# Attention and quantised feed-forward on eight cores: where the first residuals land, where the sums of W_proj's pairs are kept, and which engine's queue begins the bulk transfers

## What was changed

There are three parts. First, `xr1` (residuals of the first pass) and `xr` (of the second) are placed so that `xr` of the first three row groups lie in the buffers of the chunks 60 to 62, and SyncE loads each as soon as the store out of that buffer has landed; the fourth follows behind the last chunk's. `pass1_done` is gone from all three engines. Second, `qo` grows from 9 to 11 places of 512: the first block of a pair has places that alternate (6 and 10, or 8 and 10), its two combinations are stored at once under semaphores of their own, and only the second block waits for the store of the pair before (now five combinations). Third, ScalarE begins the loads of the ring and of the residuals and the stores of `wfq` and `wpq`, between its evictions; SyncE keeps the transposes and the first eight pieces of W_proj. The order of the seven products is the same, their places in `wpq` are numbered anew.

```diff
-    qo = sb1("qo", [128, 9 * 512], BF16)
-    loraN0 = sb1("loraN0", [128, D], BF16)
+    qo = sb1("qo", [128, 11 * 512], BF16)
+    loraN0 = qo[:, 8 * 512:10 * 512]
...
+    xr1 = [sb1(f"xr1_{i}", [128, D], F32) for i in range(4)]     # behind WoT, was last
...
+    xr = [sb2(f"xr{i}", [128, D], F32) for i in range(4)]        # behind piece, was last
+    bpb = sb2("bpb", [128, D], F32)
...
-    def pass1_done(e):
-        e.wait_ge(p_wo, 2 * NCH)
-        e.wait_ge(v_ring, 2 * NJ + NB)
-        e.wait_ge(g_x1, NCH)
-        for i in range(4):
-            e.wait_ge(d_x1[i], 4 * NCH)
-        quantised(e)
...
     # sync_prog
-                if s == 2:
-                    sp_x(e, c)
...
         for q in range(4, 6):
             load_piece(e, q)
+        e.dma_start(out=bpb[:], in_=bproj_d.broadcast_to([128, D])).then_inc(d_bp, 16)
+        for gr in range(3):
+            load_xr(e, gr)
         e.wait_ge(p_wo, 2 * NCH)
         for q in range(6, NPC):
             load_piece(e, q)
+        load_xr(e, 3)
...
+    def act_loads(e, n):
+        for j in wmax_at(n - 1):
+            load_ring(e, j + NRING)
+        for j in jobs_at(n - 2):
             r0, c0, m = weight_rows(j)
             if m == 0:
                 e.wait_ge(v_q, j + 1)
                 e.dma_start(out=wfq_d[...], in_=qo[...]).then_inc(d_qs[j % 2], 16)
-            elif j % 2 == 1:
-                k = (j - 32) // 2
-                e.wait_ge(v_cq, NCB * (k + 1))
-                e.dma_start(out=wpq_d[...], in_=qo[:, 512:8 * 512]...).then_inc(d_qs[0], 16)
-            sp_ring(e, NJ + NB + j + NRING)
+            else:
+                k, odd = (j - 32) // 2, j % 2
...
+                e.wait_ge(v_cq, NCB * k + (NCB if odd else 1))
+                if odd:
+                    e.dma_start(out=dst[:, 2:7, :], in_=src[:, 1:6, :]).then_inc(d_qs[0], 16)
+                else:
+                    b = 6 + 2 * (k % 2)
+                    e.dma_start(out=dst[:, 0:2, :], in_=src[:, b:b + 2, :]).then_inc(d_qe[k % 2], 16)
+            load_ring(e, NJ + NB + j + NRING)
...
     def load_xr(e, gr):
         if gr >= 4:
             e.wait_ge(d_y[gr % 4], 16 * (gr // 4))
+        else:
+            e.wait_ge(d_x1[gr], 4 * NCH)
...
     # dve_block, jobs of W_proj
-            if odd == 0:
+            b = 6 + 2 * (k % 2)
+            if odd:
                 e.wait_ge(d_qs[0], 16 * (16 + k))
                 e.wait_ge(d_qs[1], 16 * 16)
-            dst = halves(qo[:])[:, 0:3:2, :] if odd else halves(qo[:])[:, 1:9:7, :]
+            elif k >= 2:
+                e.wait_ge(d_qe[k % 2], 16 * (k // 2))
+            else:
+                e.wait_ge(p_lo, NJ // 2)
+            dst = halves(qo[:])[:, 0:2, :] if odd else halves(qo[:])[:, b:11:10 - b, :]
...
     # scalar_prog: behind every slot n of the first pass
             act_slot(e, n)
+            act_loads(e, n)
...
             act_slot(e, n + 3)
+            if c < NCH:
+                load_x(e, c)
+            act_loads(e, n + 3)
...
-            if t == 0:
-                pass1_done(e)
-                e.dma_start(out=bpb[:], in_=bproj_d.broadcast_to([128, D])).then_inc(d_bp, 16)
-                for gr in range(CPT):
-                    load_xr(e, gr)
```

More of the change, by code:

```diff
@@ L41 @@
 PRODUCTS = [
[L42 to L45, removed]
+    (4, [(0, 1, 1), (1, 1, 1)]),
+    (5, [(0, 0, 1), (1, 0, 1)]),
+    (2, [(0, 1, 1), (0, 0, -1)]),
+    (3, [(0, 0, 1), (1, 1, 1)]),
     (6, [(0, 0, 1)]),
     (0, [(1, 0, 1), (1, 1, -1)]),
-    (5, [(1, 1, 1)]),
+    (1, [(1, 1, 1)]),
 ]
@@ L140, in build_program @@
     d_xr, d_x1, d_ring, d_qs = sems("d_xr", 4), sems("d_x1", 4), sems("d_ring", NRING), sems("d_qs", 2)
-    d_kT, d_oT = sems("d_kT", 2), sems("d_oT", 2)
+    d_kT, d_oT, d_qe = sems("d_kT", 2), sems("d_oT", 2), sems("d_qe", 2)
     d_wf, d_pc, d_bp, d_x1T, d_xb = (sems("d_wf", 4), sems("d_pc", NPC), sem("d_bp"),
@@ L194, in build_program @@
     sTm_sb = sb1("sTm_sb", [128, D], BF16)
-    mask4 = sb1("mask4_s", [128, 512], BF16)
     ksum = sb1("ksum", [128, 2 * CPT * H], F32)
-    pad1 = sb1("pad1", [128, 352], BF16)
+    pad1 = sb1("pad1", [128, 864], BF16)
     WoT = sb1("WoT", [128, 8 * D], BF16)
-    loraN = [loraN0, sb1("loraN1", [128, D], BF16)]
+    xr1 = [sb1(f"xr1_{i}", [128, D], F32) for i in range(4)]
+    loraN = [loraN0, sb1("loraN1", [128, D], BF16)[:]]
     identf = sb1("identf_s", [128, 128], F32)
@@ L209, in build_program @@
     osq_sb = sb1("osq_sb", [128, D], BF16)
+    mask4 = sb1("mask4_s", [128, 512], BF16)
     ap_sb = [sb1(f"ap{i}", [128, D], BF16) for i in range(2)]
@@ L218, in build_program @@
     R1 = lambda k, c: rows1[:, 4 * k + c % 4:4 * k + c % 4 + 1]
-    xr1 = [sb1(f"xr1_{i}", [128, D], F32) for i in range(4)]
     pS = s1.enter_context(nc.psum_tensor("pS", [128, 1024], F32))
@@ L243, in build_program @@
     rows2 = sb2("rows2", [128, 36], F32)
-    xr = [sb2(f"xr{i}", [128, D], F32) for i in range(4)]
-    bpb = sb2("bpb", [128, D], F32)
     R2 = lambda k, gr: rows2[:, 4 * k + gr % 4:4 * k + gr % 4 + 1]
@@ L306, in quantised @@
         e.wait_ge(d_qs[1], 4 * NJ)
+        for i in range(2):
+            e.wait_ge(d_qe[i], 2 * NJ)
     def upd_no(t, p, s, u):
@@ L410, in sp_jobs @@
             for r in range(NRING):
-                sp_ring(e, r)
-        for j in wmax_at(n):
-            sp_ring(e, j + NRING)
+                load_ring(e, r)
         if n == SC_C:
             for i in range(NB):
-                sp_ring(e, NJ + i + NRING)
-        for j in jobs_at(n - 1):
+                load_ring(e, NJ + i + NRING)
+    def act_loads(e, n):
+        for j in wmax_at(n - 1):
+            load_ring(e, j + NRING)
+        for j in jobs_at(n - 2):
             r0, c0, m = weight_rows(j)
@@ L422, in sp_jobs, with load_ring @@
                             in_=qo[:, j % 2 * 1024:j % 2 * 1024 + 1024]).then_inc(d_qs[j % 2], 16)
-            elif j % 2 == 1:
-                k = (j - 32) // 2
-                e.wait_ge(v_cq, NCB * (k + 1))
[L426 to L429, removed]
-            sp_ring(e, NJ + NB + j + NRING)
-    def sp_ring(e, r):
+            else:
+                k, odd = (j - 32) // 2, j % 2
+                dst = wpq_d[:, k // (KH // 2), :, k % (KH // 2) * 512:
+                            k % (KH // 2) * 512 + 512].transpose([1, 0, 2])
+                src = qo[:].rearrange("p (m x) -> p m x", x=512)
+                e.wait_ge(v_cq, NCB * k + (NCB if odd else 1))
[5 more added lines that the diff above has]
+            load_ring(e, NJ + NB + j + NRING)
+    def load_ring(e, r):
         if r >= 2 * NJ + NB:
@@ L455, in sp_oT, with load_x @@
                               in_=ap_sb[c % 2][:]).then_inc(d_oT[c % 2], 16)
-    def sp_x(e, c):
+    def load_x(e, c):
         if c >= 4:
@@ L977, in dve_block @@
         if j >= 32:
-            sums = ([(3, 1, 2, OP.add), (4, 8, 2, OP.subtract), (5, 0, 1, OP.subtract),
-                     (7, 0, 2, OP.add)] if odd else [(6, 1, 8, OP.add)])
+            sums = ([(2, b, 1, OP.add), (3, 10, 1, OP.subtract), (4, 0, b, OP.subtract),
+                     (5, 0, 1, OP.add)] if odd else [(b + 1, b, 10, OP.add)])
             for out, a, b, op in sums:
@@ L1241, in scalar_prog @@
             act_slot(e, n)
+            act_loads(e, n)
             act_slot(e, n + 1)
+            act_loads(e, n + 1)
             if 0 <= c - 2:
@@ L1245, in scalar_prog @@
             act_slot(e, n + 2)
+            act_loads(e, n + 2)
             if c < NCH:
@@ L1253, in scalar_prog @@
                 act_sr(e, c)
+            act_loads(e, n + 4)
             act_slot(e, n + 5)
+            act_loads(e, n + 5)
         for t in range(NT1):
```

## The program it belongs to

```
q, k, v = x Wq^T, x Wk^T, x Wv^T            # 8 heads of 128, chunks of 64 rows
o_t = q_t state + tril(q_t k_t^T) v_t ;  state += k_t^T v_t
o   = rmsnorm(o / max(|q . cumsum(k)|, 1)) * norm_w
x1  = layernorm(x + o Wo^T)
Wq8 = clip(round(W / s), -128, 127) * s,    s = max|W| / 127
h   = gelu(x1 Wfc8^T + b_fc + 2 (x1 A_fc^T) B_fc^T)
y   = layernorm(x1 + h Wproj8^T + b_proj + 2 (h A_proj^T) B_proj^T)
```

## Baseline

| | |
|---|---|
| median of 3 runs (lowest to highest) | 2814.31 us (2804.72 to 2817.25) |
| the profiled execution, its time | 2818.91 us |
| its span, slowest of 8 cores | 2817.4 us (the cores: 2780.2 to 2817.4) |
| TensorE busy | 2723.8 us, 97% |
| VectorE, ScalarE, GpSimd busy | 46%, 34%, 17% |
| DMA share of the first 14 of 40 slices | 0.8 to 0.9 and more |

### Profiler output for the unedited kernel

How to read it: one execution, slowest core, us unless ns; L and a number is a source line. 1 busy time by engine, 2 the same in 40 slices (tenths; PEclk the granted TensorE clock), 3 DMA queues, 4 the chain that set the end, 5 groups by cost and what they waited for, 6 DMA issues and landing times.

```text
span 2817.4 us, 41384 instructions; the slowest of 8 cores (2780.2 to 2817.4 us)
## 1 busy us (share of the span) xinstructions
PE 2723.8 (97%) x13958; PEld 1282.3 (46%) x13958; DVE 1303.8 (46%) x2364; ACT 967.8 (34%) x1619; POOL 475.7 (17%) x437
## 2 busy tenths in 40 slices
PE   6999999999989889979999999999999999999998
PEld 2545554444444445434444444444444444444443
DVE  2677876766667765342242143143234134134134
ACT  2333333333333234522422422432432432432341
POOL 1211112333222222111110110110110110110110
PEclk9999999999999999989999999999999999999999
DMA  9999988989999997695585595495586576577453
GB/s 179 193 216 214 237 209 162 219 209 197 198 204 204 200 194 205 199 301 150 184 277 153 168 294 156 155 292 170 157 271 184 160 254 205 156 237 226 154 203 120
DMA packets 337469, 568.00 MB, mean 202 GB/s; under 512 B 213024, under 2 KB 249120, under 8 KB 308032
## 3 DMA queue, kind: packets, MB, share of 16 engines
q1 hardware_dynamic: 262160, 221.70, 33.5%
q10 hardware_dynamic: 31968, 229.39, 25.0%
q0 software_dynamic: 43136, 114.27, 17.2%
HBM read 464.08 MB, written 106.95 MB: 203 GB/s over the span
## 4 chain that ended last, share of the span: by engine, by line
PE 88%; DMA 6%; DVE 3%; issue 1%; SPq 1%; ACT 0%; POOL 0%; DVEq 0%; ACTq 0%; POOLq 0%
PE pB L811 30%; PE pB L800 26%; PE pR L626 13%; PE pR L631 7%; PE pR L684 7%; DMA wpq<-qo 4%; PE pR L811 2%; PE pA L672 1%; PE pA L669 1%; PE pS L660 1%; PE pA L643 1%; DVE qo L973 1%; PE pS L717 1%; DMA wq_lo<-wqT 1%; DMA x1s<-xr 1%
## 5 line engine op out<-in xcount | busy, mean ns | idle before, releaser
L811 PE MATMUL pB<-x_fm,WfcT 128*128 128x512 bf16 x3856 | 834.9, 379 | 0.0
L811 PEld LDWEIGHTS pB<-x_fm,WfcT 128*128 128x128 bf16 x3856 | 377.3, 98 | 455.0
L800 PE MATMUL pB<-piece,cb 128*128 128x512 bf16 x2560 | 556.9, 380 | 18.2 <-DVE cb L996 18.2
L1150 ACT ACTIVATE h_sb<-pB,bfc_sb,svm 128x512 bf16<-128x512 f32 x482 | 368.2, 777 | 364.9 <-PE pB L811 364.4
L996 DVE TENSOR_TENSOR cb<-h_sb 128x4096 bf16<-128x4096 bf16 x80 | 181.3, 2284 | 672.4 <-ACT h_sb L1150 672.4
L1010 DVE SCALAR_TENSOR_TENSOR xr<-pB,svm,xr 128x512 f32<-128x512 f32 x384 | 272.2, 746 | 270.9 <-PE pB L800 244.2
L800 PEld LDWEIGHTS pB<-piece,cb 128*128 128x128 bf16 x2560 | 250.8, 98 | 321.7 <-issue 20.8
L1205 ACT ACTIVATE junk<-xr 128x1024 bf16<-128x1024 f32 x62 | 65.5, 1057 | 701.1 <-PE pB L800 664.4
L626 PE MATMUL pR<-x_fm,WqT 128*128 128x512 bf16 x1024 | 248.2, 394 | 25.4 <-ACT WqT L1234 25.4
L604 POOL DMA_DIRECT2D y<-xr x63 | 34.5, 548 | 1334.4 <-DVE xr L1030 1321.8
L684 PE MATMUL pR<-WoT,o2f 128*128 128x512 bf16 x1024 | 246.8, 385 | 9.3 <-DMA o2f<-ap 8.6
(11 more groups left out here) (98 smaller groups left out, 2069.0 us busy)
## 6 DMA issues: line engine op xcount, KB each, us to landing
piece<-wpq ACTq DMA_DIRECT2D x216, 1024.0 KB, 7.2
xr<-x SPq DMA_DIRECT2D x64, 512.0 KB, 7.4
wst<-wfcT SPq DMA_DIRECT2D x64, 512.0 KB, 6.3
x1s<-xr POOLq DMA_DIRECT2D x64, 512.0 KB, 6.8
wst<-wprojT SPq DMA_DIRECT2D x64, 512.0 KB, 6.2
y<-xr POOLq DMA_DIRECT2D x63, 512.0 KB, 4.3
xr<-x1s SPq DMA_DIRECT2D x60, 512.0 KB, 7.3
x1b<-x1s POOLq DMA_DIRECT2D x16, 1024.0 KB, 9.0
```

The lines of the kernel that those rows point to most:

```text
L800: return e.matmul(pM(p, s)[:], a, w[:, k % 8 * 512:k % 8 * 512 + 512], start=(k == 0), stop=(k == KH - 1))
L811: mm = e.matmul(ph, WfcT[fc // 8][:, dc * 1024 + fc % 8 * 128:dc * 1024 + fc % 8 * 128 + 128], x1_fm[:, dc * T1:(dc + 1) * T1], start=(dc ...
L1150: e.activation(h_sb[:, fc * T1:(fc + 1) * T1], ph, AF.Gelu, bias=bfc_sb[:, fc:fc + 1], scale=svm[:, 0:1]).then_inc(a_g, 1)
```

## Measured

Run time went up by 3.1%.

The changed kernel takes 2904.05 us (median of four runs, 2891.42 to 3164.02) against 2815.78 us for the kernel before in the same session. Single executions of any of these kernels can be several per cent longer, with some cores at a lower clock; the ratios leave those out. The ratio is 1.0312, with a 95% interval of 1.0251 to 1.0373. It is slower by 3.1%, where 0.9% faster was forecast. In the profiled execution seven of the eight cores lose about 50 to 100 us (spans 2854 to 2906 us); core 0 has a span of 2794.1 us.

A forecast was written before the change was run, and what follows sets the result against it. TensorE was taken to bound the kernel, idle for only 93.6 of 2817.4 us. The terms 17 + 3 + 8 + 2 - 5 = 25 us gave 2789 us, between 2770 and 2811 us; faster by over 0.5% with chance 0.73.

The forecast's parts named there:

- The transposes, alone in their queue, should come no later: Transposes left in SyncE's queue once ScalarE begins the bulk: claimed to land no later, with no us in the sum.
- granted clock: TensorE's clock: some 3 us back from a steadier engine in the pair stage, 2 us between the passes (clock 0.83).
- The "5 us" for ScalarE's waits in order: Cost of ScalarE waiting for VectorE before each ring load and store, 128 times, between evictions freeing TensorE's banks: 5 us.
- The rival that the prediction priced at 2835 us: VectorE lags, ScalarE stands behind it, evictions come late: 0.4 us per 128 issues, 51 us; any slower result had chance 0.09.
- 17 of 23 us: W_proj pair stage: 17 of TensorE's 23.0 us wait before the low-rank products gone, through alternating places.
- 8 of 18.2 us: Between the passes: 8 of TensorE's 18.2 us wait gone, through one load for four, one addition and fewer updates.
- the estimated 7: Between the passes, behind the last chunk's store: one load estimated at 7 us, where four took 10.47 us.
- The sum of the two gains, 30 us before ScalarE's share: Pair stage (17 us and 3 us of clock) plus between the passes (8 us and 2 us of clock), before 5 us cost.
- 25 were forecast: The two TensorE waits without clock: 17 us in the pair stage and 8 us between the passes.

## Looking back

### Why the prediction was wrong

The main cause of the slowdown is the third part of the change: in the attention pass the bulk transfers (weight blocks, residuals, quantised weights) went into ScalarE's hardware DMA queue while the transposes stayed in SyncE's. With that part alone undone the kernel took 0.9908 of the time before, against 1.0312 with it. Both the transposes and the weight blocks landed late, and TensorE waited for the transposes and for VectorE, which waited for the blocks. The second queue goes with this loss, and ScalarE's waits do not. This table has, for the slowest core of each kernel, TensorE's busy time from 100 to 1000 us and the DMA rate there, and behind them the time as a ratio to the kernel before:

| kernel | TensorE busy of 900 us | GB/s | ratio |
|---|---|---|---|
| before: bulk and transposes in SyncE's queue | 867.3 | 205 | 1 |
| the change | 825.5 | 193 | 1.0312 |
| the change, bulk in SyncE's queue again | 873.3 | 208 | 0.9908 |
| the same, and ScalarE with all its new waits and a copy behind each | 864.4 | 208 | 0.9904 |
| the change, transposes in ScalarE's queue too | 866.5 | 205 | 1.0198 |
| the kernel before, bulk in ScalarE's queue | 816.3 | 190 | 1.0264 |

The four kernels with bulk and transposes in one queue keep 864 to 873 us busy, the two with two queues 816 to 825. The means of the eight cores say the same: 869, 879, 879 and 867 us against 834 and 823. GpSimd's queue runs beside them in all six. That the fifth kernel is still at 1.0198 has other reasons: ScalarE, with 128 transposes more to begin (some 215 us), now comes late itself, and TensorE waits for it for 10.3 us from 100 to 1150 us, against 0.2 us in the changed kernel; a part of its loss is not explained.

Point by point:

- "The transposes, alone in their queue, should come no later" is the step that failed, and its size alone would turn the sign: the forecast 2789 us and 38.5 us more are 2828. TensorE's wait for the transposed output, as the mean of the eight cores' totals, was 8.5 us before and 47.0 us after; with the bulk back in SyncE's queue it was 12.1 us, and with everything in ScalarE's 13.1 us. The prediction took the order in a queue for the only thing that delays a transfer. It left out that the engines behind both queues are the same and were nearly full: the DMA share before was 0.86 to 1.00 in this pass. The packets themselves got longer: 256-byte packets of the transposes took 32 ns in the mean before and 47 ns after (100 to 1050 us, slowest cores), with the same median of 18 ns.
- The sum also had no term for the bulk transfers themselves, as if they were no slower in their new queue. VectorE, which takes the maximum of each weight block in order with its attention work, waited for blocks for 9.0 us from 100 to 500 us before and for 41.8 after (8.7 with the bulk back in SyncE's queue, 15.5 with everything in ScalarE's; means of the cores). TensorE's wait for the bank that VectorE frees rose with it, from 8.1 to 19.5 us over the run.
- On two cores TensorE also waited for 44.6 and 29.3 us for the transpose of the second pass's input, and for this no term stood either. TensorE's granted clock from 100 to 1000 us, which the forecast had rising, went from 0.982 to 0.968 (means of the cores).
- The Trainium skill has this in "DMA: Bandwidth & Descriptors", section "Issuing engines are not separate DMA queues": transfers from any issuing engine run on the same 16 DMA engines and interleave, so that a second issuer saves only the time of the issue. By that rule the third part could have gained almost nothing, and the trace agrees in that nothing was gained. The measured loss goes beyond it: the rate fell from 205 to 193 GB/s.
- The "5 us" for ScalarE's waits in order were too high if anything, although the DMAs that ScalarE had to begin were 253 and not 128 (some 113 us of issuing on the slowest core): with every one of those waits and a copy behind each, and no bulk in its queue, the kernel took 0.9904 of the time before, the same as without them. The rival that the prediction priced at 2835 us (evictions held up behind VectorE) gave the right side of the outcome for the wrong reason: in the changed kernel TensorE waited for ScalarE for 0.2 us from 100 to 1150 us.
- The stage in which W_proj's blocks are rounded in pairs was forecast to give back 17 of 23 us, as the first block of a pair no longer waits for the store before. With parts one and two alone (the new places of the residuals and the split stores, without the move to ScalarE's queue), the wait for VectorE's rounding is 8.8 us in the mean of the eight cores against 21.7 us before, 13 us less; on the slowest core it stayed at 20.3 us. Right in direction, and 17 was too high by 4 us. In the changed kernel most of it was lost again (18.7 us left).
- Between the passes 8 of 18.2 us were forecast to go. Measured was 10.4 us left on the slowest core, and 8.8 against 14.0 us in the mean of the cores, with the bulk on either engine: two thirds of the forecast by the mean. One load and one addition (2.35 us) replaced four of each, though the one load took 24.89 us and not the estimated 7, as ScalarE began pieces of W_proj at 1280 us (eight from there on, 1 MB each), SyncE two more just ahead of it and the transpose of `x1b` behind it at 1283.5 us; it was made up for by a store of 3.33 instead of 16.07 us. With the bulk on SyncE the one load took 10.12 us, so it was no shorter than the 10.47 us before.
- The sum of the two gains, 30 us before ScalarE's share, was near the mark for the parts it belonged to: they bring 0.9%, 26 us. Partly that is luck. The two waits gave 18 us in the mean of the cores where 25 were forecast, and the rest came from elsewhere; the granted clock, from which 5 us were expected, rose from 0.982 to 0.994 from 100 to 1000 us.

Open stay: why packets take longer with two queues (whether it needs the transposes in one of them wasn't tried); why the third part costs 4.0% on top of the other two and 2.6% on the kernel before; and why 253 DMAs of 512 bytes each in ScalarE's queue beside the bulk on SyncE made the kernel take 1.44 times the time.

### What to carry to other kernels

Where the DMA engines are near a share of 1, as here, a second issuing queue need not bring new bandwidth and can cost some. Before moving transfers to another engine's queue, ask what else is in flight in the old one, and which engine works in order behind the transfers that move. Here it was transposes of 256-byte packets, with 3.7 us to landing on TensorE's path, and weight blocks that VectorE had to have before it could go on. Measure such a move by itself: parts one and two were worth 0.9%, and the third hid it behind a loss of 4%. A DMA share that rises while GB/s fall is the sign to look for.

### What the runs showed of the hardware

- Bulk transfers and DMA transposes in two hardware queues moved 190 to 193 GB/s from 100 to 1000 us (slowest cores), in one queue 205 to 208 GB/s, with the same bytes to move; GpSimd's queue ran beside them in all. Share divided by rate was 8 and 11% above that of the kernel before with two queues, and 1 to 2% below it with one (means of the cores). In the worst stretch, 1050 to 1100 us, among the last pairs of W_proj, it was 128 GB/s at a DMA share of 1.19.
- The residuals' loads alone in the second queue (0.5 MB for each chunk of about 17 us) left the rate at 209 GB/s and cost 19 us in all, with intervals that only just touch.
- In the run with the small DMAs (128 rows of 4 bytes each, 0.13 MB in 1900 us, beside a busy queue with transposes) the rate was 95 GB/s instead of 208. The 4096-byte packets of the other queue kept their median of 159 ns, but their mean rose from 215 to 476 ns: most packets are as fast as ever, and some stand for a long time.
- ScalarE can wait some 20 us in 900 for VectorE, in pieces of up to 8.6 us, without TensorE losing time, with three PSUM banks between them. With 128 transposes more to begin (some 215 us) it did hold TensorE up, by 10.3 us.
